# The normalise of two layer norms, moved from VectorE to ScalarE

**Profiler page.** How to read it: one execution, slowest core, us unless ns; L and a number is a source line. 1 busy time by engine, 2 the same in 40 slices (tenths; PEclk the granted TensorE clock), 3 DMA queues, 4 the chain that set the end, 5 groups by cost and what they waited for, 6 DMA issues and landing times.

```text
span 1121.8 us, 19278 instructions
## 1 busy us (share of the span) xinstructions
PE 987.3 (88%) x7000; PEld 822.9 (73%) x7000; DVE 681.4 (61%) x1505; ACT 589.8 (53%) x1108; POOL 732.5 (65%) x667
## 2 busy tenths in 40 slices
PE   0536896999999989887899999999999999999996
PEld 0213465777788778665688888888888888888885
DVE  5868655899999878657644454453544545344441
ACT  0112223888888888777444444454444544445442
POOL 3554234898998878898376556575665756657554
PEclk9768898999999999887899999999999999999998
DMA  9223688879979968621354655454455544555333
GB/s 223 75 75 109 135 181 151 132 156 144 158 150 148 153 126 158 82 86 41 101 113 76 142 108 91 112 108 109 100 95 116 104 109 92 106 117 101 74 53 38
DMA packets 105951, 127.62 MB, mean 114 GB/s; under 512 B 12288, under 2 KB 92160, under 8 KB 104832
## 3 DMA queue, kind: packets, MB, share of 16 engines
q1 hardware_dynamic: 81280, 92.81, 38.4%
q0 software_dynamic: 24576, 33.57, 18.3%
HBM read 79.67 MB, written 46.14 MB: 112 GB/s over the span
## 4 chain that ended last, share of the span: by engine, by line
PE 48%; POOL 1%; DVE 1%; issue 1%; ACT 0%; DMA 0%; POOLq 0%; DVEq 0%
PE y_ps L1378 15%; PE gate_ps L1356 15%; PE value_ps L1356 15%; PE xT_ps L1339 2%; POOL out L1311 1%; POOL x_rows L1301 0%; DVE hidden_lo L1460 0%; DMA x_rows<-normed_scratch,slot_row 0%; DVE xg_lo L1456 0%; DVE top_index L129 0%; DVE top_index_f L1491 0%; DVE hidden L1470 0%; ACT L1421 0%; DVE top L125 0%; DVE work L131 0%
## 5 line engine op out<-in xcount | busy, mean ns | idle before, releaser
L1311 POOL DMA_INDIRECT out<-y_rows,slot_row x128 | 205.1, 1603 | 175.9 <-ACT y_rows L1414 146.0
L1470 DVE TENSOR_TENSOR hidden<-silu_g,value_ps 128x512 f32<-128x512 f32 x128 | 88.0, 687 | 295.7 <-PE value_ps L1356 162.4
L344 POOL TENSOR_TENSOR probs_k<-probs_full,probs_k 128x512 f16<-128x512 f32 x192 | 221.6, 1167 | 48.3 <-ACT probs_k L806 46.4
L1421 ACT ACTIVATE silu_g<-gate_ps 128x512 f32<-128x512 f32 x128 | 76.6, 598 | 273.0 <-PE gate_ps L1356 272.9
L799 ACT ACTIVATE probs_full<-scoresT_ps,log 128x512 f32<-128x512 f32 x192 | 131.0, 682 | 66.7 <-PE scoresT_ps L603 60.0
L1301 POOL DMA_INDIRECT x_rows<-normed_scratch,slot_row x124 | 135.9, 1096 | 42.4 <-issue 37.2
L1378 PE MATMUL y_ps<-w_hi,hidden_hi 128*128 128x256 f32 x512 | 144.8, 283 | 1.2 <-DVE hidden_lo L1460 1.1
L1378 PE MATMUL y_ps<-w_hi,hidden_lo 128*128 128x256 f32 x512 | 144.6, 282 | 0.0
L1378 PE MATMUL y_ps<-w_lo,hidden_hi 128*128 128x256 f32 x512 | 144.4, 282 | 0.0
L806 ACT ACTIVATE probs_k<-probs_full 128x512 f16<-128x512 f32 x192 | 119.7, 624 | 0.0
L1356 PE MATMUL gate_ps<-xg_hi,w_hi 128*128 128x512 f32 x256 | 103.8, 405 | 1.2 <-DVE xg_lo L1456 1.2
(11 more groups left out here) (232 smaller groups left out, 2375.4 us busy)
## 6 DMA issues: line engine op xcount, KB each, us to landing
w_raw<-in_L_ffn_w SPq DMA_DIRECT2D x48, 512.0 KB, 4.1
q_stack<-q_scratch SPq DMA_DIRECT2D x96, 128.0 KB, 4.9
k_stack<-k_scratch SPq DMA_DIRECT2D x96, 128.0 KB, 7.8
x_tile<-in_x SPq DMA_DIRECT2D x4, 1024.0 KB, 5.2
h_scratch<-rec_tile SPq DMA_DIRECT2D x4, 1024.0 KB, 3.9
hacc<-h_scratch SPq DMA_DIRECT2D x4, 1024.0 KB, 5.6
q_scratch<-q_hi SPq DMA_DIRECT2D x16, 256.0 KB, 2.3
q_scratch<-q_lo SPq DMA_DIRECT2D x16, 256.0 KB, 2.6
```

The costliest lines, as they stand in the source:

```text
L344: G.tensor_tensor(probs(b, 1, n), pf[N % 4][:].rearrange("p (a q) -> p a q", a=4 if n % 3 == 2 else 2), probs(b, 0, n), ALU.subtract).then ...
L1311: G.indirect_dma_start(out=rows, out_offset=bass.IndirectOffsetOnAxis(ap=sel.idx[:, c, j, e:e + 1], axis=0), in_=ys[U % 2][:, j, :], in_of ...
L1421: A.activation(sg[ft % 2][:], GP[ft % 2][:], ACT.Silu).then_inc(silu_done, 1)
L1470: V.tensor_tensor(hf[ft % 2][:], sg[ft % 2][:], VP[ft % 2][:], ALU.mult).then_inc(hf_done, 1)
```

**Old kernel.**

| | before |
|---|---|
| median of 3 runs | 1119.05 us (1118.6 to 1121.43) |
| span of the profiled execution | 1121.8 us |
| that execution's TensorE (PE) busy | 987.3 us, 88% |
| GpSimd (POOL) busy | 732.5 us, 65% |
| VectorE (DVE) busy | 681.4 us, 61% |
| ScalarE (ACT) busy | 589.8 us, 53% |

**Reference program.**

```python
def _layernorm(x, axis=-1, eps=1e-05):
    m = jnp.mean(x, axis=axis, keepdims=True)
    v = jnp.var(x, axis=axis, keepdims=True)
    return (x - m) / jnp.sqrt(v + eps)

h = tok(x, ...)                                  # wavelets
h = h + attn(_layernorm(h), Wq, bq, Wk, bk, Wv, bv)          # 16 heads of 16, causal
h = h + ffn(_layernorm(h), router_w1, router_w2, w1, w2, w3) # 16 experts, top 32 tokens of each image
```

**Change tried.** The normalise `(x - mean) * rstd` of both layer norms becomes an Identity activation on ScalarE with a scale and a bias per partition, `rstd * x + (-mean * rstd)`. VectorE computes that bias for both tiles of an image in one more operation (`ln_shift`), into a new tile, and the step counts of `ln[n]` go from 8 to 9 an image. ScalarE normalises in the same tick in which VectorE did, after that tick's exponential and copy. `ln1_done` and `ln2_done` now count 2 an image.

```diff
+        nm = [[sb(f"neg_mean_rstd{n}_{i}", [P, 2]) for i in range(2)] for n in range(2)]
...
-                g.wait_ge(ln[n], 8 * b + 4)
+                g.wait_ge(ln[n], 9 * b + 4)
...
-                        pe.wait_ge(ln1_done, b + 1)
+                        pe.wait_ge(ln1_done, 2 * (b + 1))
...
+            def normalise(n, b, dst, done):
+                act.wait_ge(ln[n], 9 * (b + 1))
+                for tt in range(2):
+                    A.activation(dst[:, tt, :], hacc[:, tiles(b), :][:, tt, :], ACT.Identity, bias=nm[n][b % 2][:, tt:tt + 1],
+                                 scale=yy[n][b % 2][:, tt:tt + 1]).then_inc(done, 1)
...
                     b, r = due(t, EX + 1)
                     if b >= 0:
                         probs_hi(b, r)
+                    b, r = due(t, LN1 + 7)
+                    if r == 0:
+                        if b:
+                            act.wait_ge(xT_ps, b)
+                        normalise(0, b, hn1, ln1_done)
+                    b, r = due(t, LN2 + 6)
+                    if r == 0:
+                        if b:
+                            act.wait_ge(hT_ps, b)
+                            act.wait_ge(hn_out, 16 * b)
+                        normalise(1, b, hn2, ln2_done)
...
-            def normalise(n, b, dst, done):
-                v.wait_ge(ln[n], 8 * b + 8)
-                for tt in range(2):
-                    ins = V.tensor_scalar(dst[:, tt, :], hacc[:, tiles(b), :][:, tt, :], mv[n][b % 2][:, tt, 0:1],
-                                          yy[n][b % 2][:, tt:tt + 1], ALU.subtract, ALU.mult)
-                ins.then_inc(done, 1)
+            def ln_shift(n, b):
+                v.wait_ge(ln[n], 9 * b + 8)
+                V.scalar_tensor_tensor(nm[n][b % 2][:], mv[n][b % 2][:, :, 0], -1.0, yy[n][b % 2][:], ALU.mult, ALU.mult).then_inc(ln[n], 1)
...
                     if r == 7:
-                        if b:
-                            v.wait_ge(xT_ps, b)
-                        normalise(0, b, hn1, ln1_done)
+                        ln_shift(0, b)
...
                     if r == 6:
                         ln_rstd(1, b)
-                        if b:
-                            v.wait_ge(hT_ps, b)
-                            v.wait_ge(hn_out, 16 * b)
-                        normalise(1, b, hn2, ln2_done)
+                        ln_shift(1, b)
```

More of the change, by code:

```diff
@@ L333, in rstd @@
             def rstd(n, b):
-                g.wait_ge(ln[n], 8 * b + 4)
+                g.wait_ge(ln[n], 9 * b + 4)
                 if b >= 2:
-                    g.wait_ge(ln[n], 8 * (b - 2) + 8)
+                    g.wait_ge(ln[n], 9 * (b - 2) + 9)
                 G.tensor_scalar(ye[n][b % 2][:], mv[n][b % 2][:, :, 1], EPS, 1.0, ALU.add, ALU.mult).then_inc(pw[n], 1)
@@ L527, in ticks @@
                     if r == 0:
-                        sp.wait_ge(ln2_done, b + 1)
+                        sp.wait_ge(ln2_done, 2 * (b + 1))
                         sp.dma_start(hn_dram[b * S:(b + 1) * S].rearrange("(t p) d -> p t d", p=P), hn2[:]).then_inc(hn_out, 16)
@@ L750, in ticks @@
                     if r == 0:
-                        pe.wait_ge(ln2_done, b + 1)
+                        pe.wait_ge(ln2_done, 2 * (b + 1))
                         pe.wait_ge(k_lo, 2 * min(b + 6, B))
@@ L974, in ln_aggr @@
             def ln_aggr(n, b):
-                v.wait_ge(ln[n], 8 * b + 2)
+                v.wait_ge(ln[n], 9 * b + 2)
                 for tt in range(2):
@@ L979, in ln_half @@
             def ln_half(n, b):
-                v.wait_ge(ln[n], 8 * b + 4)
+                v.wait_ge(ln[n], 9 * b + 4)
                 V.tensor_scalar(xh[n], mv[n][b % 2][:, :, 1], EPS, -0.5, ALU.add, ALU.mult).then_inc(ln[n], 1)
             def ln_first(n, b):
-                v.wait_ge(ln[n], 8 * b + 5)
+                v.wait_ge(ln[n], 9 * b + 5)
                 v.wait_ge(pw[n], 2 * b + 2)
@@ L988, in ln_second @@
             def ln_second(n, b):
-                v.wait_ge(ln[n], 8 * b + 6)
+                v.wait_ge(ln[n], 9 * b + 6)
                 V.tensor_tensor(ww[n], uu[n], yp[n][b % 2][:], ALU.mult).then_inc(ln[n], 1)
             def ln_rstd(n, b):
-                v.wait_ge(ln[n], 8 * b + 7)
+                v.wait_ge(ln[n], 9 * b + 7)
                 V.scalar_tensor_tensor(yy[n][b % 2][:], ww[n], 1.5, yp[n][b % 2][:], ALU.add, ALU.mult).then_inc(ln[n], 1)
-            def normalise(n, b, dst, done):
-                v.wait_ge(ln[n], 8 * b + 8)
-                for tt in range(2):
-                    ins = V.tensor_scalar(dst[:, tt, :], hacc[:, tiles(b), :][:, tt, :], mv[n][b % 2][:, tt, 0:1],
-                                          yy[n][b % 2][:, tt:tt + 1], ALU.subtract, ALU.mult)
-                ins.then_inc(done, 1)
+            def ln_shift(n, b):
+                v.wait_ge(ln[n], 9 * b + 8)
+                V.scalar_tensor_tensor(nm[n][b % 2][:], mv[n][b % 2][:, :, 0], -1.0, yy[n][b % 2][:], ALU.mult, ALU.mult).then_inc(ln[n], 1)
             tp = Chain(v, top_chain, 0, 0)
```

**Effect.** New time over old: 1.0044, so close to no change.

The changed kernel takes 1125.43 us, the kernel before 1119.05 us (medians of 13 runs each, 6.4 us apart). The ratio, which this text goes by, is 1.0044, with a 95% interval of 1.0030 to 1.0058: slower by 0.44%, some 4.9 us. The profiled execution after spans 1124.9 us. The expert stage did not pay for it: its first gate matmul starts at 547.4 us instead of 542.6, and from there to the end it is 577.5 us instead of 579.2. In these two traces the loss lies before it.

What follows compares the result with a forecast made beforehand. In attention TensorE was taken as nearest to a bound, the expert stage as unchanged. Half of 9.2 us of TensorE waits, 4.6 us, plus 1 us at the start: 1119.05 - 5.6 = 1113.5 us, range 1106 to 1121.

Steps and rivals of the forecast that it cites:

- VectorE's relief is on the path: In attention, VectorE loses about 60 us of normalises; half of TensorE's 9.2 us of waits, 4.6 us, plus 1 us, won.
- ScalarE has room: In attention, ScalarE waited 3.1 us per image for TensorE, against 1.9 us of new work, so it mostly has room.
- The activation costs 0.472 us, as q_hi: ScalarE's 64 new 128x256 activations in attention take 0.472 us each, 1.9 us more per image.
- The new VectorE operation costs at most 0.19 us: VectorE's 32 added two-element operations cost at most the small reciprocal's 0.19 us; net saving near 3.4 us per image.
- The consumers come several ticks later, so the latency does not matter: Both consumers of a normalised tile in attention come several ticks after it, so its latency should not matter.
- The strongest way to the other side: Activations ahead of ScalarE's next exponential delay scores, GpSimd, TensorE: 15 us cost against 9.2 won, about 1125 us; slower: 0.17.

**Why the prediction was wrong.**

The forecast was 1113.5 us, 5.6 us faster, with 0.58 for faster. The change made the kernel 0.44% slower (1.0030 to 1.0058), 1125.43 us against 1119.05.

The main cause is the normalise's place in ScalarE's ordered queue, which took back more than the relief of VectorE gave. The normalise there first waits for VectorE's last small operation and then runs for 1.1 us, ahead of the short copies that feed q, k, x, the row maximum and the router. With both normalises left out the kernel was 0.91% faster than before, with the change 0.44% slower: 1.35% have to be explained. One pair of kernels isolates nearly half of it. With VectorE's normalise left out, and on ScalarE the same activations without that wait, the kernel was 0.76% faster than before (0.9924); with the wait added and nothing else, 0.17% (0.9983). So the wait, ahead of these activations, took back 0.6%, 6.6 us. The activations and the small operation without it took 0.15% (from 0.9909 to 0.9924), which is not clear of the noise. The other 0.6%, from 0.9983 to 1.0044, is only in small part explained (below). In the trace of the changed kernel, ScalarE stood 9.7 us of 220 us for VectorE, VectorE's wait for q_hi, absent before, came to 10.4 us, and TensorE's wait for the row maximum's load rose from 1.2 to 5.7 us.

The wait is not the whole cause. With the small operation made short, ScalarE waited 2.2 us of those 220 instead of 9.7, and the changed kernel was still 0.29% slower than before (1.0008 to 1.0050), not clearly apart from the change.

Point by point:

- *VectorE's relief is on the path; half of TensorE's waits for it, 9.2 us in 16 images, and 1 us at the start.* Right in kind and too small: with both normalises left out the kernel was 0.91% faster, 10 us. The way was only half right: in that trace the wait for rden is gone between 200 and 420 us, but the one for xT_lo is 3.3 us, not less than the 1.8 before.
- *ScalarE has room, since it waited 3.1 us an image for TensorE and gets 1.9 us of work.* This is the step that failed. The room was a sum over an image, the new work a block at one point of an ordered queue, and the wait for VectorE ahead of it was not in the sum at all: 9.7 us in 220 us, 0.9 us an image. That wait alone took back 6.6 us. Two pairs of activations of 1.09 us and the wait make 3.1 us an image, as much as all the room there was. And even so 8.9 us of ScalarE's 32.9 us of waiting for scores were left: the block did not simply fill them.
- *The activation costs 0.472 us, as q_hi.* It measured 0.594 us. That row had one operand per partition (the bias) and read PSUM; the normalise has two and reads SBUF. The Trainium skill, "ScalarE: Activation LUTs", section "What ACT_TABLE_LOAD costs", gives 186 ns + 0.833 ns an element with immediates and about 93 ns for each per-partition operand. That makes an estimate of 585 ns for 256 elements and two such operands by that page, and the trace agrees with 594.
- *The new VectorE operation costs at most 0.19 us.* It measured 0.590 us; with one of its two inputs in PSUM it took 0.16. In time it mattered little: added alone it changed nothing that could be measured (0.9936 without it, 0.9924 with it), and making it 0.16 us long left the changed kernel at 1.0029.
- *The consumers come several ticks later, so the latency does not matter.* Not settled. With nobody reading or awaiting ScalarE's result, in the kernel built up from the relief, it was 0.9983; in the changed kernel with the consumers waiting but not reading, 1.0032; with only their wait taken away, 1.0017 (1.0002 to 1.0032), clearly apart from neither. At the end of attention the last image was normalised at 538.97 us, not 531.25, because the router's copy of the image before stood ahead of it on ScalarE. TensorE did not wait for it even then, but the normalise held up the router's SiLU behind it, and TensorE stood 1.75 us for that instead of 0.92.
- *The strongest way to the other side: the activations delay the next exponential, and with it scores, GpSimd's split and TensorE, about 1125 us.* The time came out so, but its working did not: the same activations alone, in the kernel before, cost nothing that could be measured (1.0005), so the near hit on 1125.43 us is luck. The waits in the trace point at the short copies first (VectorE for q_hi, none before, 10.4 us after), but GpSimd's wait for ScalarE's copy of the probabilities grew as well, from 21.7 to 25.8 us, so that way has a share that no run separates.

What stays open is about 0.6%, 7 us: the difference between the changed kernel (1.0044) and the one built up from the relief with all its parts but the use of the result (0.9983). Of that, at most 0.8 us is the SiLU at the end, since the built-up kernel leaves out the last image's second pair of activations; the consumers' wait may be another 0.15% (1.0032 against 1.0017, not clear of noise); the rest has no cause that a run shows. The steady part does not hold it: from the 6th to the 12th image both kernels, and the one before, take 21.2 to 21.3 us an image.

Moving the activations to later ticks did not help either (1.0043 and 1.0030): ScalarE then no longer waited for VectorE between 200 and 420 us, but TensorE waited 7.8 us of these 220 for xT_lo in one case and 7.4 us for the router's copy in the other. One activation a tick gave 1.0017 (0.9998 to 1.0036), half of the tiles on each engine 1.0013 (0.9998 to 1.0029). No place tried made the kernel faster than before.

**What to carry to other kernels.**

Before work is moved to an engine with idle time, look at what stands behind the new place in that engine's queue and at what the new work itself waits for: idle time summed over a period is no room for a block that first waits. When a wait is tested by itself, look in the trace whether the engine really stood there: a wait that is already met when the engine comes to it tests nothing. Take an operation's cost from a row with the same operands (same memory, same number of per-partition operands), not only the same shape. And ask first why the operation is slow where it is: the VectorE normalise took 0.94 us on average because it ran beside GpSimd (pairs with GpSimd standing still took 0.73 us, others up to 2.08), and giving it an operand in PSUM made it 0.475 us and the kernel 0.24% faster (0.9963 to 0.9989), with nothing moved.

**What the runs showed of the hardware.**

- VectorE's normalise of 128x256 with all tensors in SBUF took 0.395 to 1.470 us (median 0.898): pairs of them 0.73 us while GpSimd stood still, up to 2.08 beside its work. As a scalar_tensor_tensor with one operand broadcast from PSUM it took 0.470 to 0.482 us. The two-element operation went from 0.151 to 1.035 us to 0.149 to 0.160 us when one of its two inputs moved to PSUM. The Trainium skill, "SBUF — State Buffer", section "SBUF: two separate sides", describes a port pair that VectorE and GpSimd share as an exclusive lock, taken by a VectorE operation in a 2-port mode or, against a GpSimd operation that reads SBUF, with two inputs in SBUF. By that rule both forms with an operand in PSUM are free of it, and the traces agree: neither varies by more than 0.012 us.
- VectorE's operation was the one that grew. GpSimd's subtraction of the probabilities took 1.167 us on average before and 1.160 after the change, so taking VectorE's normalise away did not shorten GpSimd's operation by more than 0.007 us.
- ScalarE's wait for VectorE ahead of 1.1 us of activations cost 0.6% (0.9924 to 0.9983) with VectorE relieved. A wait that was met before ScalarE came to it (0.2 us of standing in 220) cost nothing that could be measured (1.0007, 0.9908).
